# Four PSUM banks instead of two for the projections of an attention and mixture-of-experts layer on Trainium2

## The chip, the cores and the metric

The kernel runs on the 8 cores of one Trainium2 chip, each core with one sequence of the batch, and no core sends anything to another. The metric is the device time in microseconds of the slowest core. PE is TensorE, DVE is VectorE, ACT is ScalarE, POOL is GpSimd, SP is SyncE.

## What is computed

One transformer layer over x of shape (8, 2048, 1024). After a layer norm, an attention with a local window of 128 and one global position, and a feed-forward part with two routed experts and one shared expert, both from the same normalised input:

```python
x = L0_attn_x
xn = _layernorm(x, axis=-1)
Q = split_heads(xn @ Wq.T + bq); K = split_heads(xn @ Wk.T + bk); V = split_heads(xn @ Wv.T + bv)
scores = where(mask, Q K^T / 8, -1e9)          # 16 heads of 64; band of 128 and row and column 0
attn_out = softmax(scores) V @ Wo.T + bo
g, u = silu(xn @ Wg[e]), xn @ Wu[e]            # e = 0, 1: F = 2048
routed = sum_e w[:, e] * ((g * u) @ Wd[e])     # w: top-1 of the router's logits
shared = (silu(xn @ Sg) * (xn @ Su)) @ Sd
out = x + attn_out + routed + shared
```

## The kernel before

Each core works on 16 tiles of 128 tokens. All operations are put down by `add(engine, function, r=, w=)` in one program order. An engine carries out its own in that order, and waits on semaphores are derived from the keys in `r` and `w`. A key that starts with `pb` is a PSUM bank, and reading it counts as writing: a bank has one user at a time. The six banks `pb[0]` to `pb[5]` hold 128x512 fp32 each; `pbT` and `pbU` take the transposes. A group is eight matmuls that add up in one bank (over the 1024 input features), followed by one eviction by DVE or ACT.

The stages, in order:

1. Layer norm (L414 to L471), tile by tile: load of x, statistics, eight transposes into `xnT`. After every fourth tile the Q projection of these 512 tokens (`gen_qkt_nck`, eight groups, L347) with its evictions on ACT (L353) and DVE (L359) in turn.
2. K projection (`gen_kt_itpair`, four times eight groups, also L347). Between them quarters of the next weight are loaded by POOL (`load_w_quarter`, L311, into two buffers) and transposed by PE (L327) into `ovl`.
3. V projection (`vgen_one`, L381): 32 groups in four batches of eight, `ih` = 0 for the first 16 and 1 for the others, between batches a quarter of Wv or Wo is transposed. All evictions on DVE (L386). Then the router (L518 to L559).
4. Attention, query block by query block, 1 to 15 and then 0: scores into banks 0, 1 and 5 (L607), exponentials on ACT (L625), the product with V into banks 2, 3 and 4 (L647), evictions L667 and L671. The transposed result `a_T` of every block but 0 goes to DRAM (`ascr`).
5. Output projection: for tiles 1 to 15 the block is loaded back by SP (L760, into `stg[qb % 2]`), two groups (L767, one for each half `dh` of the features), eviction with the bias by DVE into `sto[dh]` (L772), and a store by POOL to the scratch `pscr` (L776). Both halves of a tile have the same key `pscr:qb`, so the second store waits for the first one's landing. Block 0 comes last, from `a_T` in SBUF (L790, L795, L799); its transposes and the copies into `a_T` are put down (`pending_tail`, L743) behind tile 15.
6. Feed-forward part: `gu_G` (L816, banks 0 and 1, ACT), `gu_U` (L834, banks 2 and 3, DVE), `d_stage_half` (L883, all six banks), three times over.

The groups of the stages 1, 2, 3 and 5 all use the banks 5 and 4. In the V projection the choice is `bank = [5, 4][(ntl * 2 + ih) % 2]`, called with `ntl` running and `ih` fixed.

Of the kernel before, what the change touches and what calls it, by code (L numbers as in the profile page):

```python
# [39 lines left out]
class Builder:  # L40
# [5 lines left out]
    def add(self, eng, fn, r=(), w=(), dma=False, tag=""):  # L46
        rpb = tuple(k for k in r if k.startswith("pb"))
        if rpb:
            r = tuple(k for k in r if not k.startswith("pb"))
            w = tuple(w) + rpb  # L50
        op = _Op(eng, fn, r, w, dma, tag)
        idx = len(self.ops[eng])
        deps = set()
        for k in op.reads:
            st = self.state.get(k)
            if st and st["w"] is not None:
                deps.add(st["w"])
        for k in op.writes:
            st = self.state.get(k)
            if st:  # L60
                if st["w"] is not None:
                    deps.add(st["w"])
                deps.update(st["r"])
        op.deps = {d for d in deps if not (d[0] == eng == "tensor" and not dma
                                           and not self.ops[eng][d[1]].is_dma)}
        self.ops[eng].append(op)
        self.glob.append(op)
        ref = (eng, idx)
        for k in op.reads:
            self.state.setdefault(k, {"w": None, "r": []})["r"].append(ref)  # L70
        for k in op.writes:
            self.state[k] = {"w": ref, "r": []}
        return op
# [98 lines left out]
def build_program(T=2048):  # L172
# [171 lines left out]
    def gen_qk_one(dstoff, dst_keys_fn, bcol, nck, it, bank, eng):  # L344
        pkey = f"pb{bank}"
        for td in range(8):
            add("tensor", (lambda it=it, nck=nck, td=td, bank=bank: (lambda t: t.matmul(  # L347
                pb[bank][:, 0:512],
                ovl[:, WT_OFF + 1024 * td + 128 * it: WT_OFF + 1024 * td + 128 * (it + 1)],
                xnT[:, T * td + 512 * nck: T * td + 512 * (nck + 1)],  # L350
                start=(td == 0), stop=(td == 7))))(), r=[wtI(it), "xnT"], w=[pkey])
        if eng == "scalar":
            add("scalar", (lambda it=it, nck=nck, bank=bank, dstoff=dstoff, bcol=bcol: (lambda s: s.activation(  # L353
                bass.AP(big.tensor, dstoff + T * it + 512 * nck, [[PSTEP_B, 128], [1, 512]]),
                pb[bank][:, 0:512], AF.Identity,
                bias=bqkT[:, bcol + it:bcol + it + 1], scale=1.0)))(),
                r=[pkey, "bqkT"], w=list(dst_keys_fn(it)))
        else:
            add("vector", (lambda it=it, nck=nck, bank=bank, dstoff=dstoff, bcol=bcol: (lambda v: v.tensor_tensor(  # L359
                bass.AP(big.tensor, dstoff + T * it + 512 * nck, [[PSTEP_B, 128], [1, 512]]),  # L360
                pb[bank][:, 0:512],
                bass.AP(bqkT.tensor, bcol + it, [[bqkT.ap[0][0], 128], [0, 512]]),
                ALU.add)))(), r=[pkey, "bqkT"], w=list(dst_keys_fn(it)))

    def gen_qkt_nck(dstoff, dst_keys_fn, bcol, nck):
        for it in range(8):
            gen_qk_one(dstoff, dst_keys_fn, bcol, nck, it,
                       [5, 4][it % 2], "scalar" if it % 2 == 0 else "vector")

    def gen_kt_itpair(it0):  # L370
        for it in (it0, it0 + 1):
            for nck in range(NC512):
                gen_qk_one(KT_OFF, kt_k, 8, nck, it,
                           [5, 4][nck % 2], "scalar" if nck % 2 == 0 else "vector")

    def vgen_one(ntl, ih):
        wkeys = [wtI(4 * ih + j) for j in range(4)]
        bank = [5, 4][(ntl * 2 + ih) % 2]
        pkey = f"pb{bank}"
        for td in range(8):  # L380
            add("tensor", (lambda ntl=ntl, ih=ih, td=td, bank=bank: (lambda t: t.matmul(  # L381
                pb[bank][:, 0:512],
                xnT[:, T * td + 128 * ntl: T * td + 128 * (ntl + 1)],
                ovl[:, WT_OFF + 1024 * td + 512 * ih: WT_OFF + 1024 * td + 512 * (ih + 1)],
                start=(td == 0), stop=(td == 7))))(), r=wkeys + ["xnT"], w=[pkey])
        add("vector", (lambda ntl=ntl, ih=ih, bank=bank: (lambda v: v.tensor_tensor(  # L386
            bass.AP(big.tensor, V_OFF + 66 * NH * ntl + 66 * 8 * ih,
                    [[PSTEP_B, 128], [66, 8], [1, 64]]),
            pb[bank].rearrange("p (h d) -> p h d", h=8),
            bass.AP(a_nat.tensor, 512 * ih, [[a_nat.ap[0][0], 128], [64, 8], [1, 64]]),  # L390
            ALU.add)))(), r=[pkey, "a_nat"], w=list(v_k(ntl)))
# [82 lines left out]
    transpose_w_quarter(0, "WkT")  # L474
    load_w_quarter(dWk, 2, "Wk")
    gen_kt_itpair(0)
    transpose_w_quarter(1, "WkT")
    load_w_quarter(dWk, 3, "Wk")
    gen_kt_itpair(2)
    transpose_w_quarter(2, "WkT")  # L480
    load_w_quarter(dWv, 0, "Wv")
    gen_kt_itpair(4)
    transpose_w_quarter(3, "WkT")
    load_w_quarter(dWv, 1, "Wv")
# [13 lines left out]
    for ntl in range(8):  # L498
        vgen_one(ntl, 0)
    transpose_w_quarter(2, "WvT")  # L500
    load_w_quarter(dWo, 0, "Wo")
    for ntl in range(8, NT):
        vgen_one(ntl, 0)
    transpose_w_quarter(3, "WvT")
    load_w_quarter(dWo, 1, "Wo")
    for ntl in range(8):
        vgen_one(ntl, 1)
# [57 lines left out]
    def gu_preload(dW_, f_, tag=""):  # L565
        sg = stg[f_ % 4]
        gk = f"stg{f_ % 4}"
        add("gpsimd", (lambda dW_=dW_, f_=f_, sg=sg: (lambda g: g.dma_start(  # L568
            out=sg.rearrange("p (t f) -> p t f", t=8),
            in_=dW_.rearrange("(t p) f -> p t f", p=128)[:, :, 128 * f_:128 * (f_ + 1)])))(),  # L570
            w=[gk], dma=True, tag=tag)
# [184 lines left out]
    for qb in list(range(1, NT)):  # L756
        sg = stg[qb % 2]
        gk = f"stg{qb % 2}"
        if qb > 2:
            add("sync", (lambda qb=qb, sg=sg: (lambda s: s.dma_start(  # L760
                out=sg[:], in_=dascr[128 * qb:128 * (qb + 1), :])))(),
                r=[f"ascr:{qb}"], w=[gk], dma=True)
        for dh in range(2):
            bank = [5, 4][dh]
            pkey = f"pb{bank}"
            for ti in range(8):
                add("tensor", (lambda ti=ti, dh=dh, bank=bank, sg=sg: (lambda t: t.matmul(  # L767
                    pb[bank][:, 0:512], sg[:, 128 * ti:128 * (ti + 1)],
                    ovl[:, WT_OFF + 1024 * ti + 512 * dh:WT_OFF + 1024 * ti + 512 * (dh + 1)],
                    start=(ti == 0), stop=(ti == 7))))(),  # L770
                    r=[gk] + [wtI(4 * dh + j) for j in range(4)], w=[pkey])
            add("vector", (lambda dh=dh, bank=bank: (lambda v: v.tensor_tensor(  # L772
                sto[dh][:], pb[bank][:, 0:512],
                xnb[:, 512 * dh:512 * (dh + 1)], ALU.add)))(),
                r=[pkey, "xnb"], w=[f"sto{dh}"])
            add("gpsimd", (lambda qb=qb, dh=dh: (lambda g: g.dma_start(  # L776
                out=dpscr[128 * qb:128 * (qb + 1), 512 * dh:512 * (dh + 1)],
                in_=sto[dh][:])))(), r=[f"sto{dh}"], w=[f"pscr:{qb}"], dma=True)
        if qb == 14:
            gu_preload(dWg[0], 0, "g0pre")  # L780
        if qb == 15:
            gu_preload(dWg[0], 1, "g0pre")
# [1 line left out]
    pending_tail()  # L784
    pending_tail = None
    for dh in range(2):
        bank = [5, 4][dh]
        pkey = f"pb{bank}"
        for ti in range(8):
            add("tensor", (lambda ti=ti, dh=dh, bank=bank: (lambda t: t.matmul(  # L790
                pb[bank][:, 0:512], a_T[:, 128 * ti:128 * (ti + 1)],
                ovl[:, WT_OFF + 1024 * ti + 512 * dh:WT_OFF + 1024 * ti + 512 * (dh + 1)],
                start=(ti == 0), stop=(ti == 7))))(),
                r=["a_T"] + [wtI(4 * dh + j) for j in range(4)], w=[pkey])
        add("vector", (lambda dh=dh, bank=bank: (lambda v: v.tensor_tensor(  # L795
            sto[dh][:], pb[bank][:, 0:512],
            xnb[:, 512 * dh:512 * (dh + 1)], ALU.add)))(),
            r=[pkey, "xnb"], w=[f"sto{dh}"])
        add("gpsimd", (lambda dh=dh: (lambda g: g.dma_start(  # L799
            out=dpscr[0:128, 512 * dh:512 * (dh + 1)],  # L800
            in_=sto[dh][:])))(), r=[f"sto{dh}"], w=["pscr:0"], dma=True)
# [196 lines left out]
```

How the kernel before makes its waits and increments, by code:

```python
                    def run(eng):  # L145
                        for op in eng_ops:
                            for (k, v) in op.waits:
                                eng.wait_ge(sems[k], v)
                            inst = op.fn(eng)
                            if op.is_dma:
                                inst.then_inc(sems[("q", ename, op.slot)], 16)
                            elif op.inc:
                                inst.then_inc(sems[("c", ename)], 1)
# [794 lines left out]
        @blk.gpsimd  # L948
        def _(g):
            for e in ("gpsimd", "sync", "scalar"):
                n = B.qcnt[e]
                for sl in range(B.R):
                    full = 16 * ((n - sl + B.R - 1) // B.R) if n > 0 else 0
                    if full > 0:
                        g.wait_ge(B.sems[("q", e, sl)], full)
```

## Time and profile before

| | us |
|---|---|
| runs shown | 1696.92 and 1740.35 (median 1718.63) |
| profiled execution | 1696.96 |
| its span (slowest core, 4) | 1695.3 |
| spans of the eight cores | 1682.8 to 1695.3 |

The stages in the profiled execution, by the first starts of their matmuls: V projection from 241.1 to 336, router to 369, attention to 575, output projection to 663, and the feed-forward part to the end. The rows below come from the profile of core 4. Times are microseconds from the span's start, and "idle before <-releaser" is the engine's idle time ahead of the instruction with what ended it. `x8` means that eight instructions of one kind stand in one row; some matmul records are missing in a trace, so that a row may say x7.

### The profile page before, as it was taken

What the parts mean: (1) busy time and instruction counts of PE and PEld (TensorE: products, weight loads), DVE (VectorE), ACT (ScalarE), POOL (GpSimd) and SP (SyncE); (2) the same over time, 40 slices, a digit from 0 to 9 for tenths busy, and PEclk for the clock granted to TensorE, in tenths of its full rate; (3) what the DMA queues carried; (4) which work ended last, traced back from release to release, by engine and by line L of the source; (5) the groups of instructions that cost most, each with busy time, mean ns of one, the idle gap of its engine ahead of it and who ended that gap; (6) DMA issues with size and microseconds to landing.
All of it is one profiled execution on the core that took longest, in us unless ns stands there. A gap on an engine that the chain in (4) does not pass through costs nothing.

```text
span 1695.3 us, 26809 instructions; the slowest of 8 cores (1682.8 to 1695.3 us)
## 1 busy us (share of the span) xinstructions
PE 1489.9 (88%) x8424; PEld 716.4 (42%) x8424; DVE 532.0 (31%) x1051; ACT 301.0 (18%) x579; POOL 324.3 (19%) x412
## 2 busy tenths in 40 slices
PE   3567986658889788999999999999999999999993
PEld 2233432225666433444444444444444444444441
DVE  2432222245655521004651200056421000343332
ACT  2322210015555201330000013300000233000000
POOL 1000000015556321111111111111122111110211
PEclk9967999955555699999999999999999999999997
DMA  7220221000000354446642124576455445762766
GB/s 124 68 75 13 38 38 25 13 13 20 21 27 21 63 101 67 44 50 78 80 50 75 75 63 38 52 91 76 44 75 75 56 40 70 84 71 64 155 142 131
DMA packets 151099, 106.27 MB, mean 63 GB/s; under 512 B 106034, under 2 KB 126642, under 8 KB 150962
## 3 DMA queue, kind: packets, MB, share of 16 engines
q0 software_dynamic: 133952, 75.72, 33.9%
q1 hardware_dynamic: 7794, 16.27, 3.1%
q10 hardware_dynamic: 9216, 12.59, 3.0%
q8 instruction: 70, 1.15, 0.3%
q14 instruction: 67, 0.55, 0.1%
HBM read 117.60 MB, written 33.29 MB: 89 GB/s over the span
## 4 chain that ended last, share of the span: by engine, by line
PE 77%; DMA 10%; DVE 6%; issue 4%; ACT 3%; DVEq 0%; POOL 0%; POOLq 0%; SPq 0%; ACTq 0%
PE pb L834 20%; PE pb L816 19%; PE pb L883 14%; PE pb L347 7%; DMA out<-sto 5%; PE pb L647 4%; PE pb L381 4%; PE pb L607 3%; PE pb L656 2%; DMA pscr<-sto 2%; DVE big L386 1%; PE pb L767 1%; DMA ovl<-Wq 1%; ACT exT L625 1%; DMA sto<-x 1%
## 5 line engine op out<-in xcount | busy, mean ns | idle before, releaser
L883 PE MATMUL pb<-big 128*128 128x512 bf16 x1536 | 336.5, 382 | 7.4 <-DVE sto L899 7.4
L816 PE MATMUL pb<-xnT,stg 128*128 128x512 bf16 x1536 | 332.2, 379 | 0.4 <-ACT big L820 0.4
L834 PE MATMUL pb<-xnT,stg 128*128 128x512 bf16 x1536 | 332.0, 379 | 0.0
L838 DVE TENSOR_TENSOR big<-big,pb 128x512 bf16<-128x512 bf16 x192 | 132.1, 688 | 463.1 <-PE pb L834 462.5
L883 PEld LDWEIGHTS pb<-big 128*128 128x128 bf16 x1536 | 150.6, 98 | 192.9 <-issue 14.6
L820 ACT ACTIVATE big<-pb 128x512 bf16<-128x512 f32 x192 | 114.6, 597 | 657.1 <-PE pb L816 656.9
L816 PEld LDWEIGHTS pb<-xnT,stg 128*128 128x128 bf16 x1536 | 150.0, 98 | 182.1 <-issue 0.9
L834 PEld LDWEIGHTS pb<-xnT,stg 128*128 128x128 bf16 x1536 | 150.1, 98 | 181.5 <-issue 0.2
L625 ACT ACTIVATE exT<-pb 128x385 bf16<-128x385 f32 (+2 forms) x256 | 107.3, 473 | 111.7 <-PE pb L607 57.4
L347 PE MATMUL pb<-xnT,ovl 128*128 128x512 bf16 x512 | 121.2, 401 | 0.0
L637 POOL TENSOR_TENSOR exT<-exT,mskC 128x385 bf16<-128x385 bf16 x112 | 105.8, 944 | 78.6 <-ACT exT L625 78.5
L912 POOL DMA_DIRECT2D out<-sto x64 | 55.5, 915 | 224.8 <-DVE sto L901 93.4
L904 DVE COPY sto<-pb 128x512 f32<-128x512 f32 x64 | 41.6, 687 | 179.2 <-PE pb L883 179.1
L647 PE MATMUL pb<-big,exT 128*128 128x65 bf16 x720 | 86.1, 242 | 3.3 <-DVE exT L637 1.1
L381 PE MATMUL pb<-ovl,xnT 128*128 128x512 bf16 x256 | 61.9, 385 | 27.3 <-DVE big L386 26.5
L607 PE MATMUL pb<-big 64*128 64x128 bf16 x720 | 65.9, 297 | 20.6 <-ACT exT L625 19.8
L347 PEld LDWEIGHTS pb<-xnT,ovl 128*128 128x128 bf16 x512 | 51.9, 102 | 65.6 <-issue 12.6
L767 PE MATMUL pb<-ovl,stg 128*128 128x512 bf16 x240 | 61.1, 415 | 17.8 <-DVE sto L772 12.4
L637 DVE TENSOR_TENSOR exT<-exT,mskC 128x385 bf16<-128x385 bf16 x112 | 50.1, 468 | 50.1 <-ACT exT L625 48.5
L568 POOL DMA_DIRECT2D stg<-Wu x32 | 28.1, 878 | 181.0 <-PE pb L834 145.9
L568 POOL DMA_DIRECT2D stg<-Wg x32 | 28.2, 882 | 164.4 <-PE pb L816 139.4
L843 DVE TENSOR_TENSOR big<-big,wbc 128x512 bf16<-128x512 bf16 x128 | 54.4, 425 | 14.0 <-DVE big L838 0.9
(140 smaller groups left out, 865.8 us busy)
## 6 DMA issues: line engine op xcount, KB each, us to landing
out<-sto POOLq DMA_DIRECT2D x96, 256.0 KB, 4.2
stg<-Wg POOLq DMA_DIRECT2D x32, 256.0 KB, 4.9
stg<-Wu POOLq DMA_DIRECT2D x32, 256.0 KB, 5.4
big<-Wd POOLq DMA_DIRECT2D x16, 512.0 KB, 6.9
stxr<-x ACTq DMA_DIRECT2D x32, 256.0 KB, 4.4
stx<-x SPq DMA_DIRECT2D x8, 512.0 KB, 3.9
sto<-x SPq DMA_DIRECT2D x8, 512.0 KB, 4.1
pscr<-sto POOLq DMA_DIRECT2D x32, 128.0 KB, 2.5
```

The source lines that it names most:

```text
L347: add("tensor", (lambda it=it, nck=nck, td=td, bank=bank: (lambda t: t.matmul(pb[bank][:, 0:512], ovl[:, WT_OFF + 1024 * td + 128 * it: WT ...
L381: add("tensor", (lambda ntl=ntl, ih=ih, td=td, bank=bank: (lambda t: t.matmul(pb[bank][:, 0:512], xnT[:, T * td + 128 * ntl: T * td + 128 ...
L607: add("tensor", (lambda co=co, kt=kt, sb=sb, pbase=pbase, tih=tih, qb=qb: (lambda t: t.matmul(pb[sb][:, co:co + 128], big[pbase:pbase + 64 ...
L625: add("scalar", (lambda sb=sb, h=h, Wd_=Wd_: (lambda s: s.activation(exT[h % 6][:, 0:Wd_], pb[sb][:, 0:Wd_], AF.Exp, scale=0.125)))(), r=[ ...
L637: add(meng, (lambda h=h, msk=msk, Wd_=Wd_: (lambda v: v.tensor_mul(exT[h % 6][:, 0:Wd_], exT[h % 6][:, 0:Wd_], msk[:, 0:Wd_])))(), r=[f"ex ...
L647: add("tensor", (lambda co=co, kt=kt, bi=bi, h=h, ob=ob, ocol=ocol, nb=len(blocks): (lambda t: t.matmul(pb[ob][:, ocol:ocol + 65], exT[h % ...
L767: add("tensor", (lambda ti=ti, dh=dh, bank=bank, sg=sg: (lambda t: t.matmul(pb[bank][:, 0:512], sg[:, 128 * ti:128 * (ti + 1)], ovl[:, WT_ ...
L816: add("tensor", (lambda f_=f_, ncs=ncs, td=td, bank=bank, sg=sg: (lambda t: t.matmul(pb[bank][:, 0:512], sg[:, 128 * td:128 * (td + 1)], x ...
L820: add("scalar", (lambda f_=f_, ncs=ncs, bank=bank: (lambda s: s.activation(big[:, H_OFF + T * f_ + 512 * ncs:H_OFF + T * f_ + 512 * (ncs + ...
L834: add("tensor", (lambda f_=f_, ncs=ncs, td=td, bank=bank, sg=sg: (lambda t: t.matmul(pb[bank][:, 0:512], sg[:, 128 * td:128 * (td + 1)], x ...
L838: add("vector", (lambda f_=f_, ncs=ncs, bank=bank: (lambda v: v.tensor_mul(big[:, H_OFF + T * f_ + 512 * ncs:H_OFF + T * f_ + 512 * (ncs + ...
L883: add("tensor", (lambda f_=f_, ntile=ntile, bk=bkv, woff=woff: (lambda t: t.matmul(pb[bk][:, 0:512], big[:, H_OFF + T * f_ + 128 * ntile:H ...
```

## The change

Every projection group takes its bank from four instead of two: 5, 4, 3, 2 in turn. In the Q projection this goes by the output tile, in the K projection by the 512 tokens, in the V projection by the token tile, in the output projection by the running number of the group, whose last two (block 0) carry the count on. Nothing else is changed: same instructions, same order, same sizes.

```diff
     def gen_qkt_nck(dstoff, dst_keys_fn, bcol, nck):
         for it in range(8):
             gen_qk_one(dstoff, dst_keys_fn, bcol, nck, it,
-                       [5, 4][it % 2], "scalar" if it % 2 == 0 else "vector")
+                       [5, 4, 3, 2][it % 4], "scalar" if it % 2 == 0 else "vector")
 
     def gen_kt_itpair(it0):
         for it in (it0, it0 + 1):
             for nck in range(NC512):
                 gen_qk_one(KT_OFF, kt_k, 8, nck, it,
-                           [5, 4][nck % 2], "scalar" if nck % 2 == 0 else "vector")
+                           [5, 4, 3, 2][nck % 4], "scalar" if nck % 2 == 0 else "vector")
 
     def vgen_one(ntl, ih):
         wkeys = [wtI(4 * ih + j) for j in range(4)]
-        bank = [5, 4][(ntl * 2 + ih) % 2]
+        bank = [5, 4, 3, 2][(ntl + 16 * ih) % 4]
         pkey = f"pb{bank}"
...
         for dh in range(2):
-            bank = [5, 4][dh]
+            bank = [5, 4, 3, 2][(2 * (qb - 1) + dh) % 4]
             pkey = f"pb{bank}"
...
     for dh in range(2):
-        bank = [5, 4][dh]
+        bank = [5, 4, 3, 2][(30 + dh) % 4]
         pkey = f"pb{bank}"
```

## Rows read from the trace of the kernel before

**Rows 1.** The page: engines' busy time, PE's clock and DMA load in slices, one group.

```profile
PE 1489.9 (88%) x8424; PEld 716.4 (42%) x8424; DVE 532.0 (31%) x1051; ACT 301.0 (18%) x579; POOL 324.3 (19%) x412
...
PEclk9967999955555699999999999999999999999997
DMA  7220221000000354446642124576455445762766
...
L816 PE MATMUL pb<-xnT,stg 128*128 128x512 bf16 x1536 | 332.2, 379 | 0.4 <-ACT big L820 0.4
```

**Rows 2.** Waits of PE: who waited for whom, us in total, times, longest.

```profile
PE pb L381 <- DVE big L386: 26.5, 28, 1.0
...
PE pb L767 <- DVE sto L772: 13.1, 9, 4.1
...
PE pbT L327 <- DMA ovl<-Wo: 3.4, 1, 3.4
```

**Rows 3.** Line L347 (Q and K projection): what ended PE's idle time before it.

```profile
  issue: 13.5, 50
```

**Rows 4.** Order of time in the V projection: start, us, engine, instruction, idle before.

```profile
242.31 0.15 PEld L381 LDWEIGHTS pb<-ovl,xnT 128*128 128x128 bf16 x1 [0.28 <-issue]
...
245.66 1.89 PE L381 MATMUL pb<-ovl,xnT 128*128 128x512 bf16 x8 [1.01 <-DVE big L386]
247.65 0.69 DVE L386 TENSOR_TENSOR big<-pb,a_nat 128x512 bf16<-128x512 f32 x1 [2.14 <-PE pb L381]
...
248.49 1.89 PE L381 MATMUL pb<-ovl,xnT 128*128 128x512 bf16 x8 [0.94 <-DVE big L386]
...
334.34 1.89 PE L381 MATMUL pb<-ovl,xnT 128*128 128x512 bf16 x8 [0.94 <-DVE big L386]
```

**Rows 5.** The chain that ended last, two dense pieces: start, us, what.

```profile
188.89 10.74 PE pb L347 x49
...
1028.21 10.74 PE pb L816 x49
```

**Rows 6.** Line L311, the loads of weight quarters: time from issue to landing.

```profile
DMA to landing us min/median/max: 5.1/5.6/13.3
```

**Rows 7.** Windows in the V projection: busy time of each engine, clock, DMA.

```profile
262.00:290.00 28.00, 19.06 (x103) 8.40 (x104) 8.00 (x13) 2.13 (x4) 0.71 (x1) 1.00 0.12 19
...
312.00:337.00 25.00, 17.20 (x91) 7.31 (x89) 7.05 (x11) 1.63 (x3) 0.71 (x1) 1.00 0.13 22
```

**Rows 8.** Line L772, eviction of the output projection: what DVE waited for.

```profile
  DMA pscr<-sto: 27.8, 13
  PE pb L767: 27.5, 13
```

**Rows 9.** The chain that ended last, stores of the output projection: start, us to landing.

```profile
610.48 2.69 DMA pscr<-sto
...
638.43 5.37 DMA pscr<-sto
...
654.35 2.30 DMA pscr<-sto
```

**Rows 10.** Order of time in the output projection.

```profile
591.23 15.04 PE L767 MATMUL pb<-ovl,stg 128*128 128x512 bf16 x55 [5.26 <-DMA stg<-ascr]
...
603.92 0.53 POOL L776 DMA_DIRECT2D pscr<-sto  x1 [2.58 <-DMA pscr<-sto]
...
613.68 0.53 POOL L776 DMA_DIRECT2D pscr<-sto  x1 [2.67 <-DMA pscr<-sto]
...
614.48 0.53 POOL L776 DMA_DIRECT2D pscr<-sto  x1 [0.26 <-issue]
...
629.11 0.69 DVE L772 TENSOR_TENSOR sto<-pb,xnb 128x512 f32<-128x512 f32 x1 [1.56 <-PE pb L767]
...
630.33 0.53 POOL L776 DMA_DIRECT2D pscr<-sto  x1 [1.66 <-DVE sto L772]
...
654.35 0.53 POOL L776 DMA_DIRECT2D pscr<-sto  x1 [2.44 <-DMA pscr<-sto]
```

**Rows 11.** Order of time at the output projection's end.

```profile
657.36 0.41 DVE L743 COPY a_T<-pbU 128x512 bf16<-128x512 bf16 x1
...
657.92 0.63 PE L790 MATMUL pb<-ovl,a_T 128*128 128x512 bf16 x2 [2.30 <-DVE a_T L743]
```

## Prediction

> **What bounds the kernel now.** I read the page's busy shares first: TensorE (PE) is busy most of the span and runs at its upper clock nearly everywhere but in the attention slices, where the digits are 5 [rows 1]. So time can be won only where PE stands still. The second view is the list of PE's waits, with one question: which of them end on an engine that empties a PSUM bank in a line that the diff touches? Two do [rows 2]: the V projection (L381) waits 28 times, 26.5 us in all, for VectorE's eviction L386; the output projection (L767) waits 9 times, 13.1 us, for L772. The Q and K projections (L347) do not appear there at all: what ended the idle time before them is "issue" (13.5 us, 50 times), and no eviction [rows 3].
>
> The third view is the order of time inside the V stage [rows 4]. The groups of eight matmuls begin at 245.66 and 248.49: one per 2.83 us. Each begins after an idle stretch of 0.94 to 1.01 us that VectorE ends, and the eviction between them (247.65, 0.69 us) begins only when the matmuls are done. So matmul, eviction, matmul, eviction stand in a row. The code says why: `(ntl * 2 + ih) % 2` is `ih`, since `ntl * 2` is even, so all groups of one `ih` use the same bank. The two banks don't alternate. The last group looks as the first ones do (334.34).
>
> **The change part by part.**
>
> *V projection (vgen_one).* With `(ntl + 16*ih) % 4` consecutive groups take banks 5, 4, 3, 2, so a group must wait only for the eviction four groups back. What does a group cost without the wait? The dense pieces of the chain give it: 49 matmuls of 128x512 take 10.74 us, in the feed-forward stage and in the K stage alike [rows 5]. The last one's own 0.38 us (the page's mean for such a matmul, [rows 1]) taken off, 48 starts are 10.36 us, 0.216 us apart. Eight are 1.73 us. The gain for a group is 2.83 - 1.73 = 1.10 us: 0.94 of it is the row's wait, and 0.16 the part of the last matmul's 0.38 us that a next one would have overlapped. The stage has 4 batches of 8 groups, and between batches weight transposes cover the eviction, so 28 groups wait, as counted in [rows 2]. 28 x 1.10 = 31.0 us.
>
> Who is late next? VectorE needs 0.69 us in 1.73, so it follows. The weight loads do not shrink: a quarter lands 5.6 us after its issue in the middle, 13.3 at worst [rows 6]; the shortened batch of eight groups is 8 x 1.73 = 13.8 us, which still covers the worst. The last quarter of Wo is waited for already, 3.4 us [rows 2], and stays so, since its load is issued by the transposes just ahead. The clock: the stretches 262 to 290 and 312 to 337 were granted 1.00 with all these idles in them [rows 7]; fewer idles give no reason to fall. Only the first group runs at the lower level: weight loads 0.43 us apart (0.28 idle and 0.15 busy) [rows 4]; that stays. The router stage and the attention behind simply start earlier, with the same work.
>
> At this place a rule speaks against bank cycling. The Trainium skill ("TensorE: Matmul & The Clock Gate", section "A second HAM failure mode: psum-queue depth-cycling") says that a kernel with N=512 matmuls which cycled through banks idled briefly between groups and that its clock then went up and down. By that rule the stage would oscillate before and possibly after; the rows above (1.00) don't show it before.
>
> *Q and K projections.* Their groups already take turns on two banks, and the dense K row shows no wait [rows 3, 5]. Two more banks are worth 0; nothing bounds it otherwise, because a group of 1.73 us outlasts its eviction. If that cover were gone, the cost would be the 1.10 us above per group, of 64 groups; I see no reason for it.
>
> *Attention's borders.* Banks 2 and 3 are attention's output banks. Their last readers before the output projection are evictions that are through before its second tile, and before the attention nobody else holds them. I cost this at 0, hidden under the matmuls of the first tile.
>
> *Output projection (L767, L790).* PE may now run four groups ahead of VectorE instead of two. Does that shorten the stage? VectorE's waits before L772 are split evenly: 27.8 us for the store (pscr<-sto) and 27.5 us for PE, 13 each [rows 8]. The store loop: the second half of a tile is not issued before the first half has landed (both have the key pscr:qb). The store of 610.48 lands 2.69 later, at 613.17, the next is issued at 613.68, 0.51 after it, and the one after that at 614.48, 0.80 later [rows 9, 10]. A tile's period is landing + 0.51 + 0.80. From 603.92 to 654.35 there are ten tiles: 5.04 us each [rows 10]. PE needs 16 x 0.216 = 3.46 us. So on the mean the stores set the pace, and PE's lead doesn't help; it helps only where PE was late after a spell at its lower clock. There are two such bursts, and one stands for both: at 629.11 VectorE has waited 1.56 us for PE, and the store behind it follows at 630.33 [rows 10]. I take 1.56 for each burst: 3.1 us. The lower bound of the gain is 0 (the stores alone). The upper: if every store landed as the quickest shown, 2.30 us [rows 9], the tile would take 3.61, the ten tiles 36.1 instead of 50.4, and 14.3 us were gained. I stay near the low end, because 638.43's store took 5.37 us to land and such landings have nothing to do with banks [rows 9].
>
> The Trainium skill ("DMA: Bandwidth & Descriptors", section "Anatomy of one DMA") gives such a transfer about 2.0 us fixed and the rest by its bytes. By that rule a store of 128 KB would be an estimated 2.3 us, the upper bound's case; the rows show it at the quick end only.
>
> Nor does PE's lead pass the stage's ends. At its start the third tile waits for the load stg<-ascr until 591.23 [rows 10], and that is no bank. At its end L790 waits for the copy of a_T, which stands in VectorE's queue behind the last L772 [rows 11], and that one waits for a store. So the two groups that PE is ahead are not gained at the end.
>
> *Sum.* 31.0 + 3.1 = 34.1 us. The profiled execution took 1696.96 us (span 1695.3 and 1.7 around it): 1696.96 - 34.1 = 1662.9, rounded 1663. The two runs shown are 1696.92 and 1740.35, median 1718.63, so the profiled execution stands at the lower one, 21.7 below the median. If one of two runs after should lie as high above the other as here, their median would be 1663 + 21.7 = 1685.
>
> **The rivals.**
>
> *B, the output projection gains too.* If stores land quicker than shown because PE's lead spreads loads and stores, the gain goes to 14.3 us: 1697 - 31 - 14.3 = 1651.7. For it: half of VectorE's waits are for PE. Against: the mean of ten tiles. 0.07.
>
> *C, the V stage turns up a new wait.* Its batches are 7 x 1.10 = 7.7 us shorter; if the quarter for the next transposes were then late at each of the three borders by a whole middle landing, that is 5.6 x 3 = 16.8: 1680. Against: every load has a batch ahead of it. 0.08.
>
> *D, crowding.* PE's lead makes loads go out together with stores, and they land later. If each of the 13 tiles behind the third's load landed as the worst row, 5.37 us, a tile would take 6.68 instead of 5.04: 13 x 1.64 = 21.3, so 1663 + 3.1 + 21.3 = 1687. For it: the page's digits for the load on DMA are 5 and 4 in this stage's two slices [rows 1]. 0.05.
>
> *E, the other side: the clock in the V stage.* If the denser stage were granted the lower level, a group would take 8 x 0.43 = 3.44 us, 1.71 more than dense. The gain of 31 us is eaten from 31 / 1.71 = 18 such groups on, of 32; with all 32 (31 already counting the slow first) the stage costs 53 us more than dense, and the time is 1663 + 53 = 1716. For it: the rule on bank cycling. Against: K and the feed-forward stage are as dense and are granted 1.00 or 9 in the digits. 0.03.
>
> *F, the change does nothing.* Were the V stage's wait not for the bank but for VectorE's queue, it would stay: 1694. Against: VectorE idles 2.14 us before each eviction [rows 4]. 0.02.
>
> **How the numbers follow.** My forecast has 0.75, and 1663 is its time. Its own range is 1660 (twice the output stage's gain) to 1666 (none there); for spells of the lower clock that fall otherwise I add two groups' worth of the lower level (2 x 1.71, rounded up to 4 us) on both sides: 1656 to 1670. The whole range goes from 1655 to 1690: it leaves out B's end and E and F, 0.12, and takes in C, D and the median with one high run. Two per cent, about what a measurement of this kernel can tell from no change, is 1663.0 by the profiled execution, just the forecast. So half of the forecast's chance, 0.375, falls on either side; B adds its 0.07 to faster, and I add 0.06 because the comparison may rest on the median before, which stands higher. Even E's 1716 is within 2% of 1697; slower is left with a run like the upper one before. Faster 0.51, same 0.47, slower 0.02.
>
> **What would show it.** In the profile after: PE's waits at L381 for L386 gone from the list; groups 1.73 us apart; the V stage 31 us shorter; L347 unchanged; L767's waits for L772 still there, though fewer; VectorE's waits at L772 nearly all for the store; a_T still ahead of L790; granted clock 1.00 in the V stage from its second group on. Wrong would be: weight quarters waited for at L327 in the V stage (C), landings of pscr above 3.5 us in the middle (D), 0.43 us spacing in V (E).

## The result and the profile after

| | us |
|---|---|
| changed kernel, median of 11 runs | 1681.87 (1662.77 to 1709.17) |
| kernel before, median of 10 runs beside it | 1696.61 |
| ratio | 0.9869, 95% interval 0.983 to 0.9909 |
| profiled execution after | 1661.12 (before 1696.96) |
| its span (slowest core, 5) | 1659.6 |

The ratio compares the means of the fast runs alone, 8 of the 11 and 9 of the 10; the others had a whole die at a lower clock or lay more than 1.5% above the fastest run of their kernel, and by the two medians alone it would be 0.991.

The same kernel was timed twice more in the study, on two chips: ratio 0.9792 (0.9772 to 0.9813, median 1663.25) and 0.9778 (0.9761 to 0.9795, median 1658.61). The first figure is higher mostly because of pairs: in six of its eleven runs (four of the eight in the ratio) two neighbouring cores of a die stood at a mean granted clock of about 0.88 instead of 0.90 and ended 15 to 35 us after the median of the other six. That happened in none of the nine runs of the other two measurements. Without the pairs the four runs left of the first measurement average 1666.6 us, a ratio of 0.983; the last few tenths of a per cent stay unexplained. What the change does is therefore read from the two later measurements and from the profiles: 35 to 38 us, 2.1 to 2.2%.

The page of the changed kernel, busy times and PE's clock in slices (lines left out are marked by three dots, here and below):

```profile
PE 1482.9 (89%) x8424; PEld 719.4 (43%) x8424; DVE 531.4 (32%) x1051; ACT 301.0 (18%) x579; POOL 325.2 (20%) x412
...
PEclk9967999755555899999999999999999999999997
```

Instructions and clock are nearly those of [rows 1], and PE is busy only 7 us less; what went is mainly idle time. The waits of PE in the changed kernel, as in [rows 2]:

```profile
PE pb L767 <- DMA stg<-ascr: 7.2, 2, 6.6
...
PE pb L767 <- DVE sto L772: 6.5, 7, 2.1
...
PE pb L790 <- DVE a_T L743: 5.7, 1, 5.7
...
PE pbT L327 <- DMA ovl<-Wo: 3.7, 1, 3.7
```

The row for L381 and L386, 26.5 us in 28 times before, is gone. L767's for L772 has halved, while L790's wait for `a_T` has grown from 2.3 to 5.7 us (on the eight cores from 1.7 to 2.3 before to 4.5 to 5.8). The V stage in order of time, core 5, PE's matmuls:

```profile
238.99 16.00 PE L381 MATMUL pb<-ovl,xnT 128*128 128x512 bf16 x64
...
256.86 13.98 PE L381 MATMUL pb<-ovl,xnT 128*128 128x512 bf16 x64
...
273.68 15.66 PE L381 MATMUL pb<-ovl,xnT 128*128 128x512 bf16 x64 [0.82 <-DVE ovl L338]
...
291.56 13.98 PE L381 MATMUL pb<-ovl,xnT 128*128 128x512 bf16 x64
```

Each batch of 64 matmuls is now one piece. Two of them take 13.98 us, which is 63 starts 0.216 us apart and the last matmul's 0.38. The other two take 1.7 to 2.0 us more. The first has groups at the lower clock at its start, as in the kernel before [rows 4]. The third is new, and the windows say why (busy times of PE, weight loads, DVE, ACT, POOL; then clock, DMA share, GB/s):

```profile
273.00:279.00 6.00, 5.32 (x17) 2.12 (x18) 1.12 (x2) 0.00 (x0) 0.70 (x1) 0.72 0.54 87
279.00:290.00 11.00, 10.79 (x56) 5.04 (x54) 4.63 (x7) 0.34 (x1) 0.00 (x0) 1.00 0.01 1
```

PE is granted 0.72 on the mean in the first six microseconds, that is the lower of its two levels (1.2 and 2.4 GHz) for more than half of them, and 1.00 afterwards. Core 1 of the same execution has no such spell, though the same wait of 0.82 us stands ahead of the batch:

```profile
271.73 13.97 PE L381 MATMUL pb<-ovl,xnT 128*128 128x512 bf16 x64 [0.82 <-DVE ovl L338]
```

The stages, each from the first or last start of its line's matmuls, as medians of the eight cores of a profiled execution (us). V is from the first to the last start of L381; attention from the first of L607 to the first of L767; output projection from there to the first of L816.

| kernel | V | attention | output projection |
|---|---|---|---|
| before | 94.8 | 205.9 | 86.5 |
| changed | 66.1 | 204.3 | 80.8 |

That is 28.7 + 1.6 + 5.7 = 36.0 us, and the profiled executions differ by 35.8. The medians of the router and of the feed-forward part are unchanged within 0.3 us. In the output projection VectorE's waits before L772 after the change, to be set beside [rows 8]:

```profile
  DMA pscr<-sto: 31.7, 17
  PE pb L767: 19.6, 9
```

This view is of one core, and the cores differ. On the eight cores of the kernel before, the waits for PE come to 23.3 to 29.1 us (median 24.3); after the change to 16.2 to 28.6 (median 22.5). The waits for stores have a median of 28.9 us before and 25.8 after.

### The profile page after: what moved, and what is told of

It reads as the page before. It is cut to its first block, busy times and chain, and to the rows that moved or that the text cites. A ratio compares the mean times of both kernels' runs of the same rounds, so it can differ in the third digit from the quotient of the medians.

```text
span 1659.6 us, 26839 instructions; the slowest of 8 cores (1648.6 to 1659.6 us)
## 1 busy us (share of the span) xinstructions
PE 1482.9 (89%) x8424; PEld 719.4 (43%) x8424; DVE 531.4 (32%) x1051; ACT 301.0 (18%) x579; POOL 325.2 (20%) x412
## 4 chain that ended last, share of the span: by engine, by line
PE 77%; DMA 11%; DVE 4%; issue 3%; ACT 3%; POOL 0%; DVEq 0%; POOLq 0%; SPq 0%; ACTq 0%
PE pb L834 20%; PE pb L816 20%; PE pb L883 14%; PE pb L347 7%; DMA out<-sto 6%; PE pb L647 4%; PE pb L381 4%; PE pb L607 3%; DMA pscr<-sto 2%; PE pb L656 2%; DMA ovl<-Wq 1%; ACT exT L625 1%; DVE sto L899 1%; ACT ovl L332 1%; DMA sto<-x 1%
## 5 line engine op out<-in xcount | busy, mean ns | idle before, releaser
L816 PE MATMUL pb<-xnT,stg 128*128 128x512 bf16 x1536 | 332.2, 379 | 0.4 <-ACT big L820 0.4
L816 PEld LDWEIGHTS pb<-xnT,stg 128*128 128x128 bf16 x1536 | 150.1, 98 | 182.0 <-issue 1.2
L637 POOL TENSOR_TENSOR exT<-exT,mskC 128x385 bf16<-128x385 bf16 x112 | 106.7, 953 | 75.8 <-ACT exT L625 75.7
L347 PE MATMUL pb<-xnT,ovl 128*128 128x512 bf16 x512 | 120.5, 400 | 0.0
L607 PE MATMUL pb<-big 64*128 64x128 bf16 x720 | 65.9, 296 | 20.6 <-ACT exT L625 19.8
L347 PEld LDWEIGHTS pb<-xnT,ovl 128*128 128x128 bf16 x512 | 51.8, 102 | 65.1 <-issue 11.5
L767 PE MATMUL pb<-ovl,stg 128*128 128x512 bf16 x240 | 58.1, 400 | 13.7 <-DMA stg<-ascr 7.2
L637 DVE TENSOR_TENSOR exT<-exT,mskC 128x385 bf16<-128x385 bf16 x112 | 48.6, 455 | 50.2 <-ACT exT L625 48.7
L381 PE MATMUL pb<-ovl,xnT 128*128 128x512 bf16 x256 | 59.6, 396 | 0.8 <-DVE ovl L338 0.8
```

The lines of the kernel that those rows point to most:

```text
L607: add("tensor", (lambda co=co, kt=kt, sb=sb, pbase=pbase, tih=tih, qb=qb: (lambda t: t.matmul(pb[sb][:, co:co + 128], big[pbase:pbase + 64 ...
L637: add(meng, (lambda h=h, msk=msk, Wd_=Wd_: (lambda v: v.tensor_mul(exT[h % 6][:, 0:Wd_], exT[h % 6][:, 0:Wd_], msk[:, 0:Wd_])))(), r=[f"ex ...
L816: add("tensor", (lambda f_=f_, ncs=ncs, td=td, bank=bank, sg=sg: (lambda t: t.matmul(pb[bank][:, 0:512], sg[:, 128 * td:128 * (td + 1)], x ...
```

## The experiments

Each was timed beside the kernel before on the same chip: e1 to e4 on one, e5 to e8 on a second, e9 to e12 on a third. First the parts alone. "A pair at 0.88" stands for two neighbouring cores at the lower mean clock, as in the first measurement.

**e1, V alone.** Only this line of the diff:

```diff
-        bank = [5, 4][(ntl * 2 + ih) % 2]
+        bank = [5, 4, 3, 2][(ntl + 16 * ih) % 4]
```

> Only the V projection takes its bank from four; Q, K and output projection keep theirs. Theory 1 (the gain is the V stage's, and what is lost between the profiled execution, 35.8 us less, and the runs, about 22 us less, comes with the denser V stage, as a lower clock of pairs of cores): the profiled execution takes 1696.7 - 29 = 1668, the V stage 66 us as in the changed kernel, and the runs spread upwards as those of the changed kernel do, ratio 0.985 to 0.99, with pairs of cores at 0.88 in about half of the runs. Theory 2 (the pairs come with PE's lead in the output projection and the way the cores then enter the feed-forward part): same profile, but runs close together, ratio 0.983, no pairs at 0.88.

Measured: 0.9817 (0.9796 to 0.9838), V stage 64.1, attention 204.2, output projection 85.6 us. The gain of the V stage is here with nothing else, and six of the seven runs lie between 1662 and 1670 us, with no pair at 0.88. So in these runs a dense V stage alone doesn't bring the pairs out.

**e2, V on the two old banks, but in turn.**

```diff
-        bank = [5, 4][(ntl * 2 + ih) % 2]
+        bank = [5, 4][ntl % 2]
```

> The V projection alternates between the two old banks (5 and 4 by the token tile), all else as before. Theory 1: two banks are enough, since an eviction of 0.69 us fits into a group of 1.73: V stage 66 us, ratio as e1 within 0.3%. Rival (a lead of one group is too short, because the eviction starts late): groups over 1.8 us and some waits of L381 for L386.

Measured: 0.9821 (0.9794 to 0.9847), V stage 65.8 us. The slowest core's V stage, same view as above:

```profile
243.36 16.09 PE L381 MATMUL pb<-ovl,xnT 128*128 128x512 bf16 x64
...
261.31 13.98 PE L381 MATMUL pb<-ovl,xnT 128*128 128x512 bf16 x64
```

No group waits for an eviction. The median is 1.7 us above e1's only because five of the eight cores have the spell of the lower clock in the third batch, against three in e1; cores without it take 64.1 to 64.3 us here and 63.8 to 64.2 in e1. The third and fourth bank do nothing here: what was missing was the alternation of two.

**e3, output projection alone.**

```diff
-            bank = [5, 4][dh]
+            bank = [5, 4, 3, 2][(2 * (qb - 1) + dh) % 4]
...
-        bank = [5, 4][dh]
+        bank = [5, 4, 3, 2][(30 + dh) % 4]
```

> Only the output projection (tiles 1 to 15 and block 0) takes four banks. Stores set the pace there: 0 to 4 us less, ratio 0.998 to 1.0, DVE's waits at L772 for PE fall below 20 us, L790 waits longer for a_T. Theory 1: runs close together as before. Theory 2: pairs of cores at 0.88 in half of the runs, ratio above 1.003. The rival of a full gain: 14 us less, ratio 0.992.

Measured: 0.9999 (0.9972 to 1.0025); output projection 83.1 us against 86.5, by the profiles 3 us less, which the timing can neither show nor exclude. A single profile doesn't show it either: e7 has two banks there and also stands at 83.1. One of twelve runs had a pair at 0.88. DVE's waits before L772 and the wait of L790, slowest core:

```profile
  DMA pscr<-sto: 38.2, 18
  PE pb L767: 14.1, 6
```

```profile
PE pb L790 <- DVE a_T L743: 4.1, 1, 4.1
```

On this core VectorE waits for stores what it no longer waits for PE: 27.5 (PE) and 27.8 us (stores) on core 4 before, 14.1 and 38.2 now. Over eight cores the shift is smaller: the medians go from 24.3 and 28.9 to 17.1 and 32.2 us.

**e4, Q and K projections alone.**

```diff
-                       [5, 4][it % 2], "scalar" if it % 2 == 0 else "vector")
+                       [5, 4, 3, 2][it % 4], "scalar" if it % 2 == 0 else "vector")
...
-                           [5, 4][nck % 2], "scalar" if nck % 2 == 0 else "vector")
+                           [5, 4, 3, 2][nck % 4], "scalar" if nck % 2 == 0 else "vector")
```

> Only the Q and K projections take four banks. Both theories: no wait is removed, 0 us, ratio 0.998 to 1.002, clock 0.9 on all cores.

Measured: 0.9994 (0.9978 to 1.001). Nothing, as expected.

Now the whole and its pairs of parts, all on one chip, to see whether the 0.987 of the first measurement comes from the parts together.

**e5, the changed kernel again** (no edit).

> The changed kernel once more, beside kernels with parts of it. The parts on their own came to 0.982 (V), 1.000 (output projection) and 0.999 (Q and K); their product is 0.981. Theory 1 (the parts add up; the 0.987 measured first belongs to that measurement, in which pairs of cores stood at 0.88 in 7 of 11 runs): ratio 0.979 to 0.984, pairs at 0.88 rare. Theory 2 (the parts together bring out the lower clock of pairs): ratio 0.985 to 0.991, and again pairs at 0.88 in half of the runs.

Measured: 0.9792 (0.9772 to 0.9813), five runs from 1658 to 1667 us, no core below 0.895. Theory 1 holds: the product of the parts, 0.981, lies within the interval.

**e6, V and output projection** (the diffs of e1 and e3).

> V and output projection on four banks, Q and K on two. Theory 1: 0.981, as V alone. Theory 2, if it is the output projection that brings the pairs out once V is dense: 0.987.

Measured: 0.981 (0.9791 to 0.9829), no pair at 0.88.

**e7, V, Q and K** (the diffs of e1 and e4).

> V, Q and K on four banks, output projection on two. Theory 1: 0.981, as V alone. Theory 2, if it is Q and K together with V: 0.987.

Measured: 0.9825 (0.9801 to 0.985). The intervals of e5 and e7, the same kernel with and without the output projection's part, overlap a little; their distance, 0.33%, is 5.6 us, and the profiles put it at 81.4 against 83.1 us in that stage.

**e8, the changed kernel with split keys.** Is it the banks or the order of the stores that sets the output projection's pace? The two halves of a tile get their own key:

```diff
-                in_=sto[dh][:])))(), r=[f"sto{dh}"], w=[f"pscr:{qb}"], dma=True)
+                in_=sto[dh][:])))(), r=[f"sto{dh}"], w=[f"pscr:{qb}:{dh}"], dma=True)
```

and L801 and the reader L869 likewise.

> The changed kernel, and each half of a tile has its own key for the scratch store (pscr:tile:half), so the second half's store no longer waits for the first one's landing. It tests whether the order of the stores, and not the banks, sets the output projection's pace. Theory (stores in a row set it): a tile falls from 5.0 us towards PE's 3.46 or the loop eviction 0.69 + issue 0.5 + landing 2.5 = 3.8, ten tiles gain 10 to 13 us, ratio 0.973 to 0.976 if e5 is 0.981. Rival (the scratch buffer sto and crowded DMA set it): stores land later, 4 to 5 us, gain under 3 us.

Measured: 0.9764 (0.974 to 0.9787), output projection 75.5 us against e5's 81.4. The direction is the theory's, the size half of it: 5.9 us by the profiles (79.9 to 83.6 us on e5's cores, 74.7 to 78.1 on e8's), 4.7 by the ratios, whose intervals still overlap, where 10 to 13 were expected. VectorE's waits before L772 show what took over:

```profile
  DMA pscr<-sto: 24.3, 15
  PE pb L767: 20.2, 10
```

24.3 us still go to stores, now not to their order but to `sto`: its two halves are written again only when the last store has left them.

**e9, split keys and four result buffers.** Even tiles go to `stx0`, which the layer norm has left:

```diff
+    obuf = lambda q_, d_: (sto[d_][:] if q_ % 2 else stx[0][:, 512 * d_:512 * (d_ + 1)])
+    okeyf = lambda q_, d_: (f"sto{d_}" if q_ % 2 else f"stxh{d_}")
...
-                sto[dh][:], pb[bank][:, 0:512],
+                obuf(qb, dh), pb[bank][:, 0:512],
```

> e8 (all four-bank groups, own key for each half's store) with four buffers for the output projection's results instead of two: even tiles are written into stx0, which is free by then. In e8 VectorE still waited 24 us for stores to land before it could write sto again, and a tile took 3.7 us. Theory (sto's two buffers hold the last part): those waits go to near 0, a tile takes PE's 3.46 us, but the stage's end L790 behind a_T no longer waits for a store, 3 to 5 us less than e8, ratio 0.973 to 0.975. Rival (the stage is now bound by the loads of the blocks and by PE): no gain, ratio 0.976.

Measured: 0.9723 (0.971 to 0.9737), output projection 70.2 us. VectorE's waits (the line is L774 in this kernel):

```profile
  PE pb L769: 40.6, 27
```

No wait for a store is left. The gain over e8 is 5 us by the stage and 7 by the ratios, though e9 and e8 ran on different chips; e11, on e9's chip, stands at 0.9764 too, and the intervals of e11 and e9 don't meet.

**e10, two banks everywhere, split keys, four result buffers.** The diffs of e2, e8 and e9, and nothing of the change itself.

> No bank beyond 5 and 4 anywhere: V alternates them by the token tile, output projection as in the kernel before, but with split keys and four result buffers. If the third and fourth bank are worth nothing once evictions don't wait for stores: as e9 within 0.2%. Rival (PE's lead is worth something by itself): 2 to 5 us more than e9.

Measured on e9's chip: 0.9717 (0.9704 to 0.9731), median 1647.84 us, output projection 69.2 us. The stores on POOL, in order of time:

```profile
577.64 0.53 POOL L778 DMA_DIRECT2D pscr<-sto  x1 [1.45 <-DVE sto L774]
579.37 0.53 POOL L778 DMA_DIRECT2D pscr<-sto  x1 [1.19 <-DVE sto L774]
581.10 0.53 POOL L778 DMA_DIRECT2D pscr<-stx  x1 [1.19 <-DVE stx L774]
582.82 0.53 POOL L778 DMA_DIRECT2D pscr<-stx  x1 [1.20 <-DVE stx L774]
```

One store per 1.73 us, a tile in 3.46: PE's own pace, with two banks. The result is e9's within 0.1%: once no eviction waits for a store, the third and fourth bank are worth nothing here.

**e11, V on four banks, output projection on two, split keys** (e1 and e8).

> V on four banks, output projection on two, split keys, two result buffers. It prices the lead in the output projection with faster stores: e8 has it, this one doesn't. If the lead hides the uneven landings: 4 us more than e8, ratio 0.979. Rival: the same as e8, 0.976.

Measured: 0.9764 (0.9747 to 0.9782), output projection 76.9 us against e8's 75.5. With the stores freed of their order, PE's lead of four groups is worth 1.4 us by the profiles and nothing that the timing shows. Against e10, on the same chip and with the same two banks there, the stage takes 7.7 us longer: that is the price of having two result buffers instead of four.

**e12, the changed kernel a third time**, on the chip of e9 to e11.

> The changed kernel a third time. If 0.987 was the state of the chip or of the moment in the first measurement: 0.979 to 0.981. If the kernel falls into the lower clock of pairs by itself now and then: 0.983 to 0.990, with pairs at 0.88.

Measured: 0.9778 (0.9761 to 0.9795), four runs, no core below 0.896. On all eight cores the V stage takes 64.1 us: no spell of the lower clock in the third batch.

## Why the prediction was right, and where it wasn't

**The V projection (31.0 us): right.** Groups 0.216 x 8 apart, no waits left, 94.8 us before and 64.1 on the cores without a spell, 30.7 us. (The product was miscalculated by a little: 28 x 1.10 is 30.8.) The reason given, one bank for all groups of an `ih`, is shown by e2, where alternation alone brings the whole gain.

**"Fewer idles give no reason to fall": wrong.** The prediction held the clock at 1.00 from the second group on. In the profiled execution five of eight cores have a spell in the third batch, and their V stage is 66.1 or 66.2 us: 2.1 us of the 31 are lost. Of these, 1.7 are the spell (15.66 against 13.97), about what the prediction priced for one group at the lower level (1.71); the rest is mostly a first batch that is longer on these cores (16.00 on core 5, 15.63 on core 1). The spell follows the transposes and a wait of 0.82 us for L338. The same place of the kernel before had 1.03 us idle and kept its clock, as the row of the batch's first group and the window from 290 to 312 show:

```profile
291.16 1.67 PE L381 MATMUL pb<-ovl,xnT 128*128 128x512 bf16 x7 [1.03 <-DVE ovl L338]
```

```profile
290.00:312.00 22.00, 14.30 (x63) 5.59 (x63) 5.27 (x8) 0.21 (x1) 0.70 (x1) 1.00 0.15 24
```

In the kernel before, the stage is within 0.4 us on all cores (94.5 to 94.9), so none had the spell. Which cores have the spell changes from execution to execution (e5: three, e9: six, e12: none), and why some have it isn't shown.

**Rival E (the lower clock through the whole V stage): fell.** It would have needed 18 groups; a spell of 1.7 us is one group's worth. The Trainium skill ("TensorE: Matmul & The Clock Gate", "A second HAM failure mode: psum-queue depth-cycling") tells of a kernel that cycled through banks, idled briefly between its groups, and whose clock went up and down. This case doesn't bear that out: with 0.94 us idle between the groups the stage before held 1.00, and the spells came when these were gone. Nor does the number of banks decide it: of eight cores, five have the spell in e2 and one in e10, both with two banks, and none in e12 to six in e9 with four.

**Rival F (the wait is not for the bank): fell.** In e1 and e2, where only V's bank index differs, the wait of L381 for L386 is gone.

**Weight loads (rival C): fell.** The only wait of this kind after the change is the one that stood before, 3.7 us for Wo's last quarter against 3.4.

**Q and K (0): right**, by e4 and the row of L347 after the change, which is as in [rows 3] but for chance:

```profile
  issue: 11.5, 42
```

**The output projection (3.1 us, bounds 0 and 14.3): the size about right, the mechanism right as to what sets the pace, its two bursts not tested.** The stage took 5.7 us less in the profiled execution. Over all profiled executions with unsplit keys, four banks give 80.8, 81.4, 79.8, 82.6 and 83.1 us (changed, e5, e12, e6, e3), mean 81.5, and two banks 86.5, 85.6, 84.7, 85.5 and 83.1 (before, e1, e2, e4, e7), mean 85.1: 3.6 us. Single executions scatter by more than the 0.5 us by which the forecast misses it. The forecast took its 3.1 us from two places where PE was late after a spell at its lower clock. No run isolates them, but the granted clock fits: between 25 us after the first start of L767 and its last start, the mean over eight cores is 0.944 to 0.961 in these five executions with two banks and 0.971 to 0.985 in the five with four (0.995 to 1.00 in e8 to e11, where the stores are freed). PE waits less for banks and spends less of the stage at its lower level. How much of the 3.6 us this is, isn't shown. That the store loop sets the pace is shown by e8 and e9: splitting its key is worth 5.9 us and the buffers 5.3 more, without any change in the banks' use. That PE's lead isn't gained at the end is shown as well, as L790's wait grew by 3.4 us, nearly two groups (it is 1.2 to 2.4 us on every core of the five executions with two banks there, and 3.7 to 5.8 with four):

```profile
620.69 0.41 DVE L743 COPY a_T<-pbU 128x512 bf16<-128x512 bf16 x1
621.25 5.65 PE L790 MATMUL pb<-ovl,a_T 128*128 128x512 bf16 x16 [5.67 <-DVE a_T L743]
```

What failed is the side remark that VectorE's waits would be nearly all for the store: 19.6 us for PE are left on core 5, and on four of the eight cores the waits for PE are even the larger part. 6.30 of the 19.6 are one wait at 562.54, behind the third tile's load, which the prediction had named as a place that PE's lead can't pass and then left out of the remark.

**Rival B** (14.3 us in this stage) fell for the change as it was made. A gain of that size came in another kernel: e10's stage is 17.3 us shorter than before. But it took the stores' order and buffers, and not banks. The estimate of 2.3 us for such a store, worked out from the Trainium skill ("DMA: Bandwidth & Descriptors", "Anatomy of one DMA"), is met by the shortest landings and lies 0.1 to 0.3 us under the medians: 2.5 us in the kernel before, 2.6 in e5 and 2.4 in e8 (shortest 2.3, longest 4.9). The kernel before took 5.04 us a tile, where its median landing would give 2.5 + 0.51 + 0.80 = 3.8. The long landings, up to 5.4 us, and the stretches in which PE was late fill the rest; their shares were not taken apart.

**Rival D (crowding): fell.** Landings in e5, shortest, median and longest (the first profiled execution of the changed kernel has 2.3, 2.5 and 4.9):

```profile
DMA to landing us min/median/max: 2.3/2.6/4.9
```

**A term that the sum didn't have.** The attention is 1.6 us shorter in every kernel with a faster V stage and in no other (204.1 to 204.3 against 205.9 and 206.0). Before, three of its query blocks take 13.62 us instead of 12.96; after, none does. The end of one block to the end of the next, by DVE's L667, kernel before and then e1, core 0:

```profile
379.23 0.17 DVE L667 RECIPROCAL rsb<-pb 128x2 f32<-128x2 f32 x1 [0.27 <-PE pb L656]
392.85 0.17 DVE L667 RECIPROCAL rsb<-pb 128x2 f32<-128x2 f32 x1 [0.22 <-PE pb L656]
```

```profile
350.13 0.17 DVE L667 RECIPROCAL rsb<-pb 128x2 f32<-128x2 f32 x1 [0.27 <-PE pb L656]
363.09 0.17 DVE L667 RECIPROCAL rsb<-pb 128x2 f32<-128x2 f32 x1 [0.22 <-PE pb L656]
```

Attention's code and banks are the same in both. The 0.66 us can be followed back on the traces. In each of the three blocks VectorE stands still once for 0.5 us, in the run of small additions L693 to L700 at the end of the block before, with nothing ahead of it but its own instruction. Its next multiplications (L637) then come too late for PE, which waits for them and for L662. Waits in the attention, kernel before, core 0, first of VectorE and then of PE:

```profile
DVE r0tmp L700 <- DVE r0tmp L696: 0.5, 1, 0.5
DVE r0tmp L700 <- DVE r0tmp L700: 0.5, 1, 0.5
DVE r0tmp L696 <- DVE r0tmp L693: 0.5, 1, 0.5
```

```profile
PE pb L656 <- DVE r0tmp L662: 1.3, 5, 0.4
PE pb L647 <- DVE exT L637: 1.1, 4, 0.4
```

In e1 the two waits of PE are 0.6 (2 times) and 0.4 us (once), and VectorE's three are gone; one of 0.5 us stands elsewhere, at L633, where no block gets longer by it. All eight cores of the kernel before, e3 and e4 have the three waits, and no core of any kernel with the shorter V stage has one of them. Three times 0.66 is 2.0 us; a few tenths of it are lost again elsewhere in the stage. Why VectorE stands still at these places, and why they move when the V stage is shorter, is not shown.

**The sum.** 34.1 forecast; 35.8 in the profiled execution, out of 28.7 (31.0), 5.7 (3.1) and 1.6 (0). The 1663 us are met by e5 (1663.25) and lie 4 us above e12. That the total is so near is in part luck: V gave 2.3 us less than its term, output projection and attention 2.6 and 1.6 more. The median of the first measurement, 1681.87, lies in the range only because its upper end was drawn for runs like the upper one before. What lifted it were pairs of cores at 0.88, which no step of the working has.

**The chances.** Faster by more than two per cent had 0.51, a smaller difference 0.47. The first measurement, 1.3%, is the second case. The later ones, 2.1 and 2.2%, stand just past the line, and one of their intervals reaches back over it. So the nearly even split was sound, but not its remark that a measurement of this kernel can tell no less than two per cent from no change: e4's interval reaches 0.2% to either side of its ratio, e3's 0.3%.

**What stays open.** Where in the span the pairs lose their 15 to 35 us is not known, as no profiled execution shows them. That they come with the density of V (e1, e2) or with the parts together (e5, e12) was not borne out: e1, e5, e6 and e12 had none, e2 had four cores at 0.88 in one of its runs, e3 a pair in one of twelve, the kernel before in one of the 23 beside e1 to e4. The six of eleven in the first measurement have no cause that these runs show.

## What to carry to other kernels

Count the alternation, not the banks: write out the index of a buffer for the order in which its loop really runs. An index that is right for one nesting (`ntl * 2 + ih` with `ih` inside) is constant in the other, and the trace shows it as one eviction between each two groups. And before more buffers are given to a producer, look at what the consumer waits for: here it waited for stores that a shared key had put in a row and for two result buffers, and freeing both made the output projection 17 us shorter with its banks left as they were.

## What the runs showed of the hardware that was not expected

PE fell to its lower clock level inside an otherwise dense stage, after transposes and a wait of 0.82 us, on some cores and not on others of one execution (0.72 on the mean from 273 to 279, 1.00 after it). Two neighbouring cores of a die can run a whole execution at a mean of 0.88 where most others have 0.90, and end 15 to 35 us later. And VectorE can stand still for 0.5 us between two of its own instructions, at the same three places on all eight cores and in every kernel with the long V stage, and at none of them in the kernels with the short one. It cost 0.66 us each time.
